# A decoder layer on one core: scan products for two states at a time, work moved from VectorE to ScalarE, and the experts' first layer computed transposed

### Which function is being tuned?

```python
# 1. Mamba (inner width 512, 16 states)
xs, z = split(lora_linear(x, w_in))            # the LoRA product is folded into w_in
u     = silu(conv4(xs) + conv_b)
dt, B, C = split(u @ w_xproj.T)                # 64, 16, 16
delta = softplus(dt @ w_dt.T + b_dt)
h_t   = exp(delta_t * A) * h_(t-1) + (delta_t * u_t) * B_t     # per channel and state
y     = (sum over states of h_t * C_t + u * Dp) * silu(z)
x     = layernorm(x + lora_linear(y, w_out))
# 2. cross-attention, 16 heads over 361 keys, then layernorm
# 3. top-2 of 8 experts
h  = gelu(xe @ W1[e] + b1[e])                  # 256 -> 1024
ye = h @ W2[e] + b2[e]                         # 1024 -> 256
x  = layernorm(x + weighted sum of the two experts' rows)
```

### What does the change do?

In Mamba, GpSimd makes `du * B` for two states in one instruction (ring of eight buffers, four units ahead). The term `u * Dp` becomes a matmul with a diagonal matrix, the first of each sum on TensorE; what VectorE did for it becomes the product with `silu(z)`, which GpSimd did before. The norm's subtract and multiply and the copies of the turned x1 move from VectorE to ScalarE. Softplus is done in halves of 800 elements; the compare and the first product of its series become ScalarE activations, and of the first quad only one half is ready before the scans. The first quad's products use six PSUM banks in place of two. In the experts' stage GpSimd copies the tile's W1 (128 x 2048) to a fixed place, and layer 1 takes it as weights with x as 128 moving columns, so that h comes out transposed; the eight transposes and the two copies of h are gone, and the loop has two parts instead of three.

```diff
-HB_RING, LEAD = 6, 3
+HB_RING, LEAD = 8, 4
...
+FIRST_TASKS = ([("xz", 0, j) for j in range(G)] + [("bcdt", 0)] + [("delta", 0, g) for g in range(G)])
...
-    def normalise(self, dve, q):
+    def shifts(self, dve, q):
         dve.wait_ge(self.rstd_ready, q - self.first + 1)
-        for s in range(QS):
-            x = self.x1[:, QS * q + s]
-            dve.tensor_scalar(x, x, self.mv[:, s, 0:1], self.rstd[:, s:s + 1],
-                              ALU.subtract, ALU.mult).then_inc(self.x1_ready, 1)
-
-    def copy_x1T(self, dve, q, c):
-        task = ("x1T", q, c)
-        self.uses.wait_full(dve, task)
-        self.uses.free(dve.tensor_copy(self.x1T[:, c], self.uses.bank(task)[:, 0:QT]), task)
...
+        dve.scalar_tensor_tensor(out=self.shift[:], in0=self.mv[:, :, 0], scalar=-1.0, in1=self.rstd[:],
+                                 op0=ALU.mult, op1=ALU.mult).then_inc(self.shift_ready, 1)
...
+    def normalise(self, act, q):
+        act.wait_ge(self.shift_ready, q - self.first + 1)
+        for s in range(QS):
+            x = self.x1[:, QS * q + s]
+            act.activation(x, x, ACT.Identity, scale=self.rstd[:, s:s + 1], bias=self.shift[:, s:s + 1]
+                           ).then_inc(self.x1_ready, 1)
+
+    def copy_x1T(self, act, q, c):
+        task = ("x1T", q, c)
+        self.uses.wait_full(act, task)
+        self.uses.free(act.copy(self.x1T[:, c], self.uses.bank(task)[:, 0:QT]), task)
...
+        halves = [dA[i][:, 512 * k:512 * k + 512] for i in (1, 0) for k in range(2)]
...
-        def gate(eng, q, gp):
-            eng.wait_ge(y_taken, HALF * (2 * q + gp + 1))
-            eng.wait_ge(zs_ready, q + 1)
-            eng.tensor_tensor(yz[:, half(gp)], yz[:, half(gp)], zs[:, q % 2, half(gp)], ALU.mult).then_inc(yz_ready, 1)
...
+        first = Uses(halves[0:2] + y_ps + halves[2:4], first_full, first_free,
+                     {task: i for i, task in enumerate(FIRST_TASKS)})
...
-                pool.wait_ge(delta_ready, q + 1)
-                pool.tensor_tensor(du[:, q % 2], delta[:, q % 2], u[:, q % 2], ALU.mult).then_inc(du_ready, 1)
-                pool.wait_ge(du_ready, q + 1)
-                clear_first(pool, q)
+            def make_du(q, gp):
+                r = 2 * q + gp
+                pool.wait_ge(delta_ready, r + 1)
+                pool.tensor_tensor(du[:, q % 2, half(gp)], delta[:, q % 2, half(gp)], u[:, q % 2, half(gp)], ALU.mult
+                                   ).then_inc(du_ready, 1)
+                pool.wait_ge(du_ready, r + 1)
+                clear_first(pool, q, gp)
...
+                    pool.wait_ge(added, V + 2 - HB_RING)
+                shape = [P, 2, HALF, QT]
+                pool.tensor_tensor(hb[:, V % HB_RING:V % HB_RING + 2],
+                                   du[:, q % 2, half(gp)].unsqueeze(1).to_broadcast(shape),
+                                   Bs[:, n:n + 2].unsqueeze(2).to_broadcast(shape),
+                                   ALU.mult).then_inc(dbu_ready, 2)
...
-                if q and at == 2:
-                    gate(pool, q - 1, 1)
-                if at == STATES + 2:
-                    gate(pool, q, 0)
-                if at == 27 and q + 1 < QUADS:
-                    make_du(q + 1)
+                if q == 0 and at == 9:
+                    make_du(0, 1)
+                if q + 1 < QUADS and at in (22, 26):
+                    make_du(q + 1, (22, 26).index(at))
...
-                act.activation(tmp[:], delta[:, q % 2], ACT.Abs).then_inc(sp_step, 1)
...
-                act.activation(tmp[:], tmp[:], ACT.Exp, scale=-1.0).then_inc(sp_step, 1)
...
-                act.activation(logs[:], tmp[:], ACT.Ln, bias=1.0).then_inc(log_ready, 1)
...
+                act.activation(tmp[:, half(gp)], delta[:, q % 2, half(gp)], ACT.Abs).then_inc(abs_ready, 1)
+                act.wait_ge(abs_ready, r + 1)
+                act.activation(tmp[:, half(gp)], tmp[:, half(gp)], ACT.Exp, scale=-1.0).then_inc(exp_ready, 1)
+
+            def softplus_third(q, gp):
+
+                act.wait_ge(exp_ready, 2 * q + gp + 1)
+                if q >= 2:
+                    act.wait_ge(dbu_ready, 2 * STATES * (q - 1))
+                act.activation(du[:, q % 2, half(gp)], tmp[:, half(gp)], ACT.Copy, scale=SERIES[0]).then_inc(third_ready, 1)
+
+            def softplus_log(q, gp):
+                r = 2 * q + gp
+                act.wait_ge(exp_ready, r + 1)
+                if r:
+                    act.wait_ge(delta_ready, r)
+                act.activation(logs[:], tmp[:, half(gp)], ACT.Ln, bias=1.0).then_inc(log_ready, 1)
+
+            def softplus_small(q, gp):
+
+                r = 2 * q + gp
+                act.wait_ge(exp_ready, r + 1)
+                if r:
+                    act.wait_ge(log_patched, r)
+                act.activation(small[:], tmp[:, half(gp)], ACT.Relu, scale=-1.0, bias=limit[:]).then_inc(small_ready, 1)
...
+                    if at in (14, 19):
+                        softplus_exp(q + 1, (14, 19).index(at))
+                    if at in (15, 20):
+                        softplus_third(q + 1, (15, 20).index(at))
+                    if at in (16, 21):
+                        softplus_log(q + 1, (16, 21).index(at))
+                    if at in (17, 22):
+                        softplus_small(q + 1, (17, 22).index(at))
...
-                        dve.tensor_scalar(small[:], tmp[:], SERIES_BELOW, None, ALU.is_lt).then_inc(series_step, 1)
-                        dve.tensor_scalar(series, tmp[:], SERIES[0], None, ALU.mult).then_inc(series_step, 1)
...
+                if part < 2:
+                    dve.wait_ge(third_ready, r + 1)
+                    if part:
+                        dve.wait_ge(series_step, 2 * r + part)
+                    dve.scalar_tensor_tensor(out=series, in0=series, scalar=SERIES[part + 1], in1=e,
+                                             op0=ALU.add, op1=ALU.mult).then_inc(series_step, 1)
+                elif part == 2:
+                    dve.wait_ge(series_step, 2 * (r + 1))
+                    dve.wait_ge(log_ready, r + 1)
+                    dve.wait_ge(small_ready, r + 1)
+                    dve.copy_predicated(logs[:], small[:].bitcast(U32), series).then_inc(log_patched, 1)
+                else:
+                    dve.wait_ge(log_patched, r + 1)
+                    dve.scalar_tensor_tensor(out=v, in0=v, scalar=0.0, in1=logs[:],
+                                             op0=ALU.max, op1=ALU.add).then_inc(delta_ready, 1)
...
-            def take_y(q, gp):
+            def gate(q, gp):
                 dve.wait_ge(added, STATES * (2 * q + gp + 1))
+                dve.wait_ge(zs_ready, q + 1)
                 if q and gp == 0:
                     dve.wait_ge(misc_full, number[("proj", q - 1, QS - 1)] + 1)
                 for i in range(HALF):
                     g = HALF * gp + i
-                    ins = dve.scalar_tensor_tensor(out=yz[:, g], in0=u[:, q % 2, g], scalar=skip[:, g:g + 1],
-                                                   in1=y_ps[i][:, 0:QT], op0=ALU.mult, op1=ALU.add)
-                    ins.then_inc(y_taken, 1)
+                    dve.tensor_tensor(yz[:, g], y_ps[i][:, 0:QT], zs[:, q % 2, g], ALU.mult).then_inc(yz_ready, 1)
 
             convs = {1: 0, 2: 1, 4: 2, 5: 3}
-            softplus_parts = {21: (0,), 22: (1,), 23: (2,), 24: (3,), 25: (4,)}
+            softplus_parts = {17: (0, 0), 18: (0, 1), 19: (0, 2), 20: (0, 3), 21: (1, 0), 22: (1, 1), 23: (1, 2), 24: (1, 3)}
+            first_parts = {3: 0, 6: 1, 7: 2, 8: 3}
...
-            softplus(0, range(len(SERIES) + 2))
+            for part in range(4):
+                softplus(0, 0, part)
...
+                if n == 0:
+                    for i in range(HALF):
+                        if V:
+                            pe.wait_ge(yz_ready, HALF * (2 * q + gp - 1) + i + 1)
+                        pe.matmul(y_ps[i][:, 0:QT], diag[:, HALF * gp + i], u[:, q % 2, HALF * gp + i],
+                                  start=True, stop=False)
                 wait_product(pe, V)
                 for i in range(HALF):
-                    if n == 0 and V:
-                        pe.wait_ge(y_taken, HALF * (2 * q + gp - 1) + i + 1)
                     ins = pe.matmul(y_ps[i][:, 0:QT], ident[:], hb[:, V % HB_RING, i],
-                                    start=(n == 0), stop=(n == STATES - 1))
+                                    start=False, stop=(n == STATES - 1))
...
+            def body(tile, s, up, down):
+                if up:
                     wait(sp, xt_full, tile.count(1))
                     load(tile.at(-1), 1 - s)
 
@@ -1649,6 +1712,17 @@
                         out=xe[:], out_offset=bass.IndirectOffsetOnAxis(ap=to_slot[:, k, s:s + 1], axis=0),
                         in_=x[:, s], in_offset=None).then_inc(dispatched, 16)
 
+            pool.wait_ge(routed, 3)
+            pool.wait_ge(w1_loaded, 16 * EXPERTS * DC)
+
+            def body(tile, s, up, down):
```

(82 more changed lines are left out.)

244 lines of the change are left out of this document (101 added, 143 removed).

### Where does the old version spend its time?

The page is one execution under the profiler, slowest core; times in us unless marked ns, Lnnn a source line. Parts: engine busy times, 40 slices in busy tenths (PEclk is TensorE's granted clock), DMA queues, the critical chain, the costliest instruction groups (busy, mean ns, idle before and its releaser), DMA issues. The chain is left out here.

```text
span 1321.7 us, 18823 instructions
## 1 busy us (share of the span) xinstructions
PE 998.9 (76%) x5264; PEld 663.7 (50%) x5265; DVE 806.2 (61%) x1563; ACT 537.8 (41%) x1382; POOL 567.8 (43%) x356
## 2 busy tenths in 40 slices
PE   6377687768757677798898998998304999999930
PEld 2133343334323334577777777777302777766630
DVE  3779888978996993577677767677500211122136
ACT  3365435536532440365555555555101333333321
POOL 0569987998899792121221311321062000000036
PEclk9698898879988888899999989899656999999975
DMA  3911210320123003656556556456551111001013
GB/s 108 342 43 50 100 62 2 124 100 2 63 111 109 0 25 80 156 132 158 140 136 163 134 141 162 117 136 160 168 188 51 32 36 32 32 32 36 28 56 106
DMA packets 97404, 127.29 MB, mean 96 GB/s; under 512 B 29012, under 2 KB 88808, under 8 KB 97240
## 3 DMA queue, kind: packets, MB, share of 16 engines
q1 hardware_dynamic: 87336, 115.72, 30.3%
q0 software_dynamic: 4096, 6.57, 1.8%
q10 hardware_dynamic: 5936, 4.57, 1.0%
HBM read 97.33 MB, written 29.49 MB: 96 GB/s over the span
## 5 line engine op out<-in xcount | busy, mean ns | idle before, releaser
L833 PE MATMUL y_ps<-hb,ident 128*128 128x400 f32 x512 | 234.8, 598 | 141.6 <-POOL hb L490 116.6
L483 POOL TENSOR_TENSOR hb<-w,Bs 128x800 f32<-128x800 f32 x128 | 255.0, 2016 | 46.9 <-DVE w L742 46.9
L833 PEld LDWEIGHTS y_ps<-hb,ident 128*128 128x128 f32 x512 | 107.2, 223 | 256.0 <-POOL hb L490 154.9
L596 ACT ACTIVATE dA<-w,decay 128x400 f32<-128x400 f32 x256 | 142.1, 588 | 197.3 <-DVE hb L717 138.0
L1130 ACT ACTIVATE prob<-prob,nmx 100x361 f32<-100x361 f32 x256 | 150.6, 590 | 141.8 <-DVE nmx L1209 141.8
L1196 DVE CUSTOM_DVE_ANT_0 prob<-s_ps,early 100x361 f32<-100x361 f32 x256 | 126.1, 530 | 60.3 <-PE s_ps L1338 57.6
L1658 POOL DMA_INDIRECT hT<-ye,from_slot x32 | 32.6, 1018 | 279.1 <-DMA ye<-y_sb 269.7
L490 POOL TENSOR_TENSOR hb<-hb,Cs 128x800 f32<-128x800 f32 x64 | 127.5, 1993 | 47.5 <-DVE hb L709 47.1
L1091 POOL COPY inv_wide<-inv 100x512 f32<-100x512 f32 x16 | 9.8, 611 | 277.8 <-DVE inv L1217 277.8
L709 DVE TENSOR_TENSOR_SCAN dA<-dA,hb 128x800 f32<-128x800 f32 x64 | 116.2, 1815 | 14.5 <-ACT dA L596 11.4
L709 DVE TENSOR_TENSOR_SCAN hb<-dA,hb 128x800 f32<-128x800 f32 x64 | 116.0, 1813 | 5.8 <-POOL hb L483 5.2
(11 more groups left out here) (209 smaller groups left out, 1518.6 us busy)
## 6 DMA issues: line engine op xcount, KB each, us to landing
k<-k_parts SPq DMA_DIRECT2D x136, 180.5 KB, 3.6
Bs<-bc_rows SPq DMA_DIRECT2D x16, 800.0 KB, 4.2
Cs<-bc_rows SPq DMA_DIRECT2D x16, 800.0 KB, 6.1
k_parts<-k_sb SPq DMA_DIRECT2D x68, 180.5 KB, 3.1
w<-in_L_ffn_W SPq DMA_DIRECT2D x16, 512.0 KB, 4.8
w<-in_L_ffn_W SPq DMA_DIRECT2D x8, 1024.0 KB, 11.9
q<-q_parts SPq DMA_DIRECT2D x68, 100.0 KB, 3.6
early<-in_ctxT SPq DMA_DIRECT2D x18, 361.0 KB, 4.8
```

Of the source, the lines that this page charges most:

```text
L483: pool.tensor_tensor(hb[:, V % HB_RING], du[:, q % 2, half(gp)], Bs[:, n].unsqueeze(1).to_broadcast([P, HALF, QT]), ALU.mult).then_inc(dbu ...
L596: ins = act.activation(dA[V % 2][:, i * QT:(i + 1) * QT], delta[:, q % 2, g], ACT.Exp, scale=decay[:, g, n:n + 1])
L833: ins = pe.matmul(y_ps[i][:, 0:QT], ident[:], hb[:, V % HB_RING, i], start=(n == 0), stop=(n == STATES - 1))
```

### What were the times without the change?

| | before |
|---|---|
| median of 3 runs | 1319.23 us (1318.07 to 1324.84) |
| profiled execution | 1323.39 us, span 1321.7 us |
| first scan of Mamba begins | 50.55 us |
| 130 to 300 us (Mamba), 170 us: DVE, POOL, PE, ACT busy | 148.84, 154.67, 125.24, 74.13 us |
| 1100 to 1260 us (experts), 160 us: PE, ACT, DVE, POOL busy | 160.00, 55.28, 32.39, 0.00 us |
| granted TensorE clock, 1100 to 1260 us | 1.00 |
| one expert tile to the next (first W2 product, 1097.07 to 1105.05 us) | 7.98 us |

### What did the forecast say?

GpSimd and VectorE were taken to share Mamba's bound, TensorE alone the experts'. 1319 - 32 (Mamba's loop) - 7 (start) - 26 (experts) = 1254 us; predicted 1255 us, range 1230 to 1285.

### Faster or slower?

New time over old: 0.9659, so faster.

The changed kernel takes 1277.78 us (median of 4 runs, 1271.90 to 1280.91), beside 1321.52 us before: a ratio of 0.9659 with the interval [0.9623, 0.9696], 43.7 us less. The profiled execution took 1276.47 us, with a span of 1274.8 us.

The account below looks back on a forecast made before the run.

Parts of the forecast that it names:

- Mamba's loop: Mamba's scans: with some coupling loss about 3.3 us per unit, so 0.27 x 120 = 32 us saved.
- its start: Mamba before the scans: the first quad's half softplus and free banks start the scans some 7 us earlier.
- the experts: Experts' stage, bound by TensorE alone: tile from 7.98 to about 7.2 us, 24 us saved, plus 2 for fill.
- a shorter fill: Experts' stage: a shorter fill gives 2 us beside the tiles' 24 us.
- The way to a slower kernel: Experts' layer 1: loads don't hide, 0.19 us per step, tile 9.7 us, kernel near 1335 us; chance of slower 0.06.
- to share the bound: Mamba's scans: GpSimd and VectorE both about 90% busy, 3.55 us per unit or 114 us per quad of 32.
- some 98 us per quad instead of 107: GpSimd in Mamba: a pair of units falls from 6.1 to 5.8 us; two gatings, about 3.8 us a quad, go.
- 3.55 us per unit: Mamba's scans in the kernel before: 31 scans take 110 us, the starting rate for the forecast saving.
- 12 us per quad off VectorE: VectorE in Mamba gives up norm (4 x 1.62 us), two softplus passes (some 5 us), two copies: 12 of about 110.

### Why was the prediction right in direction and forecast too large a gain?

The forecast was 1255 us in a range of 1230 to 1285: 32 us from Mamba's loop, 7 us from its start, 26 us from the experts. The kernel took 1277.8 us, in the range, but the gain was 43.7 us, two thirds of the 64 us forecast. Between the two profiled executions, 46.9 us apart, the three terms measured 15.3, 2.7 and 24.7 us, and 4.4 us came from stretches of which the forecast said nothing.

**The main cause of the measured 43.7 us.** Two parts of the change carry most of it, and one works against it. The experts' transposed first layer is worth 24.3 us (with the old experts' stage alone put back the kernel took 1302.1 us instead of 1277.8). The norm's move from VectorE to ScalarE is worth 16.0 us (with it alone put back, 1293.8 us). GpSimd's product for two states in one instruction costs 10.6 us (with two products of one state, 1267.2 us). What is left, 43.7 - 24.3 - 16.0 + 10.6 = 14.0 us, is what the other parts give together: the skip term, the gating and the copies of the turned x1 on other engines, softplus in halves with two passes on ScalarE and at other places, the larger ring and lead, and the first quad's banks. They weren't run apart, and the sum takes the parts to add up.

**The experts: right, and by its reason.** The forecast held that each of the 32 matmul instructions (steps) of a tile's first layer needs weights of its own, that loading them hides behind the 128 columns of the step before, at about 0.11 us a step, and that the transposes' 0.9 us go away: 7.2 us a tile, 24 us in all, and 2 us more for a shorter fill. Measured: 32 steps in 3.57 us, so 0.112 us each, a tile of 7.25 us, at a granted clock of 1.00 (2.4 GHz); the stretch of the tiles became 24.7 us shorter. The Trainium skill, TensorE: Matmul & The Clock Gate, section "Step-by-step: what each phase is for", says that weight loads are pulled ahead of matmuls in flight; the trace agrees, as a weight load is on record with 0.19 us and a step still takes 0.112. GpSimd's copy of W1 took 1.90 us where about 2.5 us had been expected, and was hidden. The way to a slower kernel, steps of 0.19 us, did not come about.

**Mamba's loop: right in sign, half in size.** 32 us were expected from it, and the 128 scans took 15.3 us less (429.3 against 444.6 us). The step that failed is the one that took GpSimd and VectorE to share the bound and so counted GpSimd's saving as a gain: by its larger product a pair of units costs 5.8 us, and a quad "some 98 us per quad instead of 107". The size was right, the pair costs 3.61 + 2.03 = 5.64 us. But GpSimd's work doesn't set the pace. GpSimd idled 61.3 us before its products with C (the scan's state times C, for every second unit), only the first of the 128 scans waited for its product with B, and with two products of one state it worked 17 us more while the kernel got 10.6 us faster. Put alone into the kernel before, the two-state product with its larger ring and lead turned 1324.3 into 1341.4 us. What a GpSimd instruction of twice the length does is to hold VectorE for longer: VectorE's steps with two SBUF inputs took up to 3.49 us for 1.06 us of work, and the 16 softplus steps that were held ended 0.84 to 0.92 us after an instruction of GpSimd. With products of one state the excess of these steps (what they took above their shortest case) falls from 28.2 to 9.9 us, and the loop runs at 420.2 / 127 = 3.31 us per unit, the rate that had been forecast for the change (3.3 us). Even that rate saves 24.4 us and not 32: the forecast started from 3.55 us per unit, read from a stretch of 110 us, while all the scans of the kernel before ran at 444.6 / 127 = 3.50.

**VectorE's relief: the work was counted, the waiting not.** The forecast took 12 us per quad off VectorE, with some 5 us for the two softplus passes, which measured 3.5. The norm, the compare, the first product of the series and the copies were 36.2 us of VectorE before (18.8 + 5.0 + 9.0 + 3.4) and did leave, 10.9 us per quad in which they stand. But the remaining softplus steps grew from 34.1 to 59.7 us for the same elements. They became twice as many; half of them stand behind odd units, where GpSimd is inside its long product, now the masked copy among them; and that product had doubled. The profile before already showed such waiting: the norm's 1.62 us for 256 elements could not be work, with 0.41 us its shortest case. The forecast used the number for what the move saves, and did not ask what would now wait in the same way. It also put VectorE at about 110 us per quad of 114; in the kernel before it was busy for 363 of 420 us, which makes 99 of 114.

**The start: expected 7 us, measured 2.7.** The last product of VectorE's chain ahead of the first scan began 3.7 us earlier (42.9 against 46.6 us), the half-size last product saved another 0.8, and the first two-state product then made the first scan wait 3.77 us instead of 1.97. With products of one state the first scan came at 45.9 us, 4.6 us earlier than before.

**Rivals that fell.** That the four-byte mask is what waits: with a byte mask the copies kept their mean of 2.5 us and the kernel took 1275.6 us. That the places of VectorE's steps alone decide: with all of them behind even units, two in a row, the kernel took 1276.6 us. GpSimd got in between the two in all 13 places, and 23.7 of the 28.2 us of excess stayed, so what better places could give is not shown. That the norm on ScalarE costs as much as it frees: taking it off ScalarE made the kernel 16.0 us slower. That GpSimd's work sets the pace: more of it, in shorter instructions, gave a faster kernel.

### What carries over to other kernels?

When two engines exclude each other for the length of an instruction, the length of the instructions of the one with slack is a cost to the one that sets the pace: merging two GpSimd instructions into one saved 17 and 24 us of GpSimd's time here and made the kernels 10.6 and 17.1 us slower. Which one sets the pace can't be read from busy time, since waiting inside an instruction counts as busy: of 420 us GpSimd was busy for 372 and VectorE for 363 in the kernel before, and for 380 and 362 in the faster one with products of one state. Compare an instruction's mean with its shortest case before pricing a move; where they differ, the gain of moving it is nearer to the mean (the norm's twelve instructions took 19.0 us on VectorE, 4.9 us by their shortest case, and moving them was worth 16.0), and whatever stays and reads two inputs from SBUF can inherit the waiting. Moving the norm to ScalarE took it out of it. VectorE's products with C, with one input in PSUM, took 0.99 us in all 64 cases; giving another step a PSUM input was not tried.

### What did the runs show of the hardware that was not expected?

- VectorE's copy under a mask waits for GpSimd with a mask of one byte as with one of four: 1.06 us alone, 2.53 and 2.49 us on average among the products.
- A VectorE step held in this way ended 0.84 to 0.92 us after GpSimd's instruction in 16 cases, less than the 0.96 to 1.06 us that it takes alone.
- Between two VectorE steps that stand right behind each other a waiting GpSimd instruction got in, in all 13 such places of the kernel with the steps behind even units: the second step of one place began at 235.37 us and ended at 237.89, 0.86 us after GpSimd's product.
- A stream of float32 weight loads and matmuls of only 128 columns ran at 0.112 us per step, as fast as the eight transposes of the kernel before (0.90 us).
